# First expert stage in 64x64 tiles, convolution in four banks: a two-layer tower on eight cores

### What does this kernel compute?

```python
x = gelu(patches(x) @ tok_weight + tok_bias)            # 25 columns wide, stride 12
# layer 0
x = x + relu_attention(layernorm(x))
f = layernorm(x)
h1 = relu(einsum("bsd,edh->bseh", f, expert_w1) + expert_b1)     # 6 experts, 64 -> 64
h2 = relu(einsum("bseh,ehf->bsef", h1, expert_w2) + expert_b2)   # 64 -> 64
y = einsum("bsef,efo->bseo", h2, expert_w3) + expert_b3
x = x + sum_of_the_top_two(y, softmax(router(f)))
# layer 1
x = x + latent_attention(layernorm(x))                   # causal softmax, rope
f = layernorm(x)
x = x + f + sum_of_the_top_two(gelu(f @ w1[e] + b1[e]) @ w2[e] + b2[e])   # 8 experts
```

### What was edited?

- The first expert stage multiplies in 64x64 tiles: four products for each pair, one for each combination of expert and image half, each in its own quarter of the array and with its own 64 rows of weights. The two image halves of a pair go to two banks (`apart`); three pairs share the two banks. In the second image half the two experts stand in turned order, so that the bias is added in two activations in the first layer.
- Weights of the first stage are stored without the zero padding (first layer) and without the block diagonal (second layer).
- Each quarter of the convolution has a bank of its own; the images are loaded in halves, and the taps of quarters 1, 2 and 3 are interleaved with other work.
- The small constants are loaded first, on their own.
- In the second expert stage, combine weights and sums of some quarters use attention's banks; the last quarter's sum is formed with tokens on the partitions, without a copy and a turn.
- The orders of work of all engines are rewritten.

```diff
-        conv_bank = [bank(0), bank(1), bank(0), bank(0)]
+        conv_bank = [bank(0), bank(1), bank(2), bank(4)]
...
-        def hidden_bank(i, n):
-            return bank(1) if i == 0 and n < SINGLE else bank(n % 2)
+        def apart(first, k):
+            return psum[:, first:first + 2, k * QCOLS:(k + 1) * QCOLS]
+
+        def hidden_view(i, c, k):
+            n = c * NE[i] + k
+            return apart(0, n % GROUP[i]) if GROUP[i] else both_images(bank(n % 2))
+
+        def group_end(i, c, k):
+            n = c * NE[i] + k
+            return (n // GROUP[i] + 1) * GROUP[i] if GROUP[i] else n + 1
...
+        def combine_bank(i, c):
+            return sa_front if i and c else o_bank
+
+        def sum_bank(i, c):
+            return sa_back if i and c % 2 else o_bank
...
+        GROUP = (NP0, 0)
...
-                load_image(1)
-                load_image(2)
-                load_image(3)
+                load_image(1, 1)
+                for c in (2, 3):
+                    load_image(c, 0)
+                    load_image(c, 1)
...
                 def hidden1(i, c, first, end):
                     for k in range(first, end):
-                        act.wait_ge(h1_done[i], c * NE[i] + k + 1)
-                        act.activation(h1[c][k][:], both_images(hidden_bank(i, c * NE[i] + k)), (ACT.Relu, ACT.Gelu)[i], bias=W[i]["b1"][:, k:k + 1]).then_inc(h1_ready[i], 1)
+                        act.wait_ge(h1_done[i], group_end(i, c, k))
+                        src = hidden_view(i, c, k)
+                        if i == 0:
+                            for s in (0, 1):
+                                ins = act.activation(h1[c][k][:, s, :], src[:, s, :], ACT.Relu, bias=W[0][("b1", "b1_turned")[s]][:, k:k + 1])
+                        else:
+                            ins = act.activation(h1[c][k][:], src, ACT.Gelu, bias=W[1]["b1"][:, k:k + 1])
+                        ins.then_inc(h1_ready[i], 1)
...
                 def hidden2(c, first, end):
                     for k in range(first, end):
-                        act.wait_ge(h2_done, c * NP0 + k + 1)
-                        act.activation(h2[c][k][:], both_images(second_bank[(c * NP0 + k) % 2]), ACT.Relu, bias=W[0]["b2"][:, k:k + 1]).then_inc(h2_ready, 1)
+                        act.wait_ge(h2_done, (c + 1) * NP0)
+                        act.activation(h2[c][k][:], apart(2, k), ACT.Relu, bias=W[0]["b2"][:, k:k + 1]).then_inc(h2_ready, 1)
...
                 def layer1(i, c, first, end):
...
-                        wait(pe, h1_ready[i], n if i == 0 and n < SINGLE else n - 1)
-                        for s in (0, 1):
-                            mm = pe.matmul(both_images(hidden_bank(i, n))[:, s, :], W[i]["w1"][:, s, 2 * k:2 * k + 2, :].rearrange("p e h -> p (e h)"), xt[2 * i + 1][c][:],
-                                           start=True, stop=True)
+                        if not GROUP[i]:
+                            wait(pe, h1_ready[i], n - 1)
+                        elif n % GROUP[i] == 0:
+                            wait(pe, h1_ready[i], n)
+                        dst = hidden_view(i, c, k)
+                        if GROUP[i]:
+                            for e in (0, 1):
+                                for s in (0, 1):
+                                    rows, half = slice(s * D, (s + 1) * D), (e + s) % 2 if i == 0 else e
+                                    mm = pe.matmul(dst[half * D:(half + 1) * D, s, :], W[i]["w1"][rows, 2 * k + e, :], xt[2 * i + 1][c][rows],
+                                                   start=True, stop=True)
+                        else:
+                            for s in (0, 1):
+                                mm = pe.matmul(dst[:, s, :], W[i]["w1"][:, s, 2 * k:2 * k + 2, :].rearrange("p e h -> p (e h)"), xt[2 * i + 1][c][:],
+                                               start=True, stop=True)
                         mm.then_inc(h1_done[i], 1)
...
                 def layer2(c, first, end):
...
                         if k == 0:
-
+                            if c == 0:
+                                pe.wait_ge(stored, 3)
                             wait(pe, hm_ready[0], n)
-                        else:
-                            wait(pe, h2_ready, n - 1)
-                        for s in (0, 1):
-                            mm = pe.matmul(both_images(second_bank[n % 2])[:, s, :], W[0]["w2"][:, k, :], h1[c][k][:, s, :], start=True, stop=True)
+                        for e in (0, 1):
+                            for s in (0, 1):
+                                half = (e + s) % 2
+                                mm = pe.matmul(apart(2, k)[e * D:(e + 1) * D, s, :], W[0]["w2"][half * D:(half + 1) * D, k, e, :],
+                                               h1[c][k][half * D:(half + 1) * D, s, :], start=True, stop=True)
                         mm.then_inc(h2_done, 1)
...
                 def sum_pair(i, c, k):
                     pe.wait_ge(hm_ready[i], c * NE[i] + k + 1)
...
+                    if token_major(i, c):
+                        for b in range(Q):
+                            j, s = divmod(b, 2)
+                            mm = pe.matmul(sum_bank(i, c)[0:L, D * b:D * b + D], last_hidden[i][c][k][:, s, L * j:L * j + L], W[i]["wo"][:, k, :], start=False, stop=(last and b == Q - 1))
...
                 def residual(i, c):
-                    dve.wait_ge(sum_turned[i], c + 1)
+                    if token_major(i, c):
+                        dve.wait_ge(o_done[i], c + 1)
+                        total = images(sum_bank(i, c))
```

More of the change, by code:

```diff
@@ L171, in build @@
         image = [sb(f"image{c}", [128, TAPS, QPAIR, 2, NBLOCK]) for c in range(1, NQ)]
-        early, late = sb("early", [128, width(PACK_EARLY)]), sb("late", [128, width(PACK_LATE)])
+        packs = {"first": PACK_FIRST, "early": PACK_EARLY, "late": PACK_LATE}
+        first, early, late = (sb(n, [128, width(pack)]) for n, pack in packs.items())
         moe_pack = [sb(f"moe_pack{i}", [128, width(p)]) for i, p in enumerate(PACK_MOE)]
-        P = {**views(early, PACK_EARLY), **views(late, PACK_LATE)}
+        P = {**views(first, PACK_FIRST), **views(early, PACK_EARLY), **views(late, PACK_LATE)}
         def tap_weights(t):
@@ L550, in _ @@
                 place_first()
+                gelu(1)
                 place_second()
                 copy_input(0, 0)
+                store(1)
+                ra_copy_v(0)
                 ra_copy_q(0)
-                ra_copy_v(0)
-                gelu(1)
-                store(1)
+                gelu(2)
+                copy_input(1, 0)
                 copy_input(0, 1)
-                gelu(2)
+                store(2)
+                gelu(3)
+                router_hidden(0)
                 ra_copy_q(1)
@@ L592, in _ @@
-                hidden2(1, 0, 1)
-                hidden1(0, 1, 2, 3)
+                router_hidden(2)
+                hidden1(0, 1, 1, 3)
+                hidden2(1, 0, 2)
+                copy_input(2, 0)
+                exponents(2)
+                hidden2(1, 2, 3)
                 copy_combine(0, 1)
-                hidden1(0, 2, 0, 1)
-                exponents(2)
-                hidden2(1, 1, 3)
+                hidden1(0, 2, 0, 2)
                 copy_input(1, 3)
+                copy_qk(0)
@@ L599, in _ @@
+                hidden1(0, 2, 2, 3)
+                weight_of_second(0, 2)
+                copy_sum(0, 1)
                 router_hidden(3)
-                copy_input(2, 0)
-                hidden1(0, 2, 1, 2)
-                weight_of_second(0, 2)
+                raise_(0)
+                sa_copy_v(0)
                 exponents(3)
[L604 to L607, removed]
+                copy_p(0)
+                hidden2(2, 0, 2)
@@ L630, in _ @@
+                weight_of_second(1, 0)
+                hidden1(1, 0, 1, 2)
                 copy_qk(2)
-                copy_sum(0, 3)
+                hidden1(1, 0, 2, 4)
+                copy_input(3, 1)
+                sa_copy_v(2)
                 raise_(2)
-                copy_input(3, 1)
+                copy_input(2, 3)
+                weight_of_second(1, 1)
                 copy_p(2)
-                sa_copy_v(2)
-                weight_of_second(1, 0)
-                hidden1(1, 0, 0, 1)
@@ L869, in sum_bias @@
                     pe.wait_ge(prepared[i], N_PREPARED[i])
-                    for b in ((bo[0],) if i == 0 else (bo[1], bo_third)):
-                        pe.matmul(o_bank[:, 0:QCOLS], b[:], ct[i][c][:], start=(b is not bo_third), stop=False)
+                    if i == 1 and c == 1:
+                        pe.wait_ge(added[2], NQ)
+                    elif i == 1 and c >= 2:
+                        pe.wait_ge(added[3], c - 1)
+                    bank_ = sum_bank(i, c)
+                    for b in ((bo[0],) if i == 0 else (bo[1], bo_third)):
+                        if token_major(i, c):
+                            for j in range(QPAIR):
```

(195 more changed lines are left out.)

494 lines of the change are left out of this document (210 added, 284 removed).

### What does the profiler show before the change?

How to read it: one execution, slowest core, us unless ns; L and a number is a source line. 1 busy time by engine, 2 the same in 40 slices (tenths; PEclk the granted TensorE clock), 3 DMA queues, 4 the chain that set the end, 5 groups by cost and what they waited for, 6 DMA issues and landing times.

```text
span 112.9 us, 2772 instructions; the slowest of 8 cores (109.9 to 112.9 us)
## 1 busy us (share of the span) xinstructions
PE 100.9 (89%) x936; PEld 86.0 (76%) x936; DVE 75.9 (67%) x424; ACT 57.9 (51%) x164; POOL 35.9 (32%) x77
## 2 busy tenths in 40 slices
PE   3949989999999999999999996999799998989930
PEld 3938777886798789898899895985788886858810
DVE  0000051294498999999889896599999899997610
ACT  5000141505288998486487375326858985242610
POOL 8970030037863303043021039816405005000000
PEclk9999999999999999999999999589999999999998
DMA  2989999991000000000000000000000000000100
GB/s 47 260 210 330 300 326 318 335 356 75 3 3 0 0 6 3 0 6 3 0 0 0 6 0 0 0 3 0 6 0 0 0 0 25 14 24 5 30 2 28
DMA packets 1645, 7.68 MB, mean 68 GB/s; under 512 B 152, under 2 KB 608, under 8 KB 1632
## 3 DMA queue, kind: packets, MB, share of 16 engines
q1 hardware_dynamic: 1632, 7.52, 21.5%
HBM read 7.18 MB, written 0.34 MB: 67 GB/s over the span
## 4 chain that ended last, share of the span: by engine, by line
PE 68%; DVE 11%; DMA 6%; ACT 5%; issue 3%; POOL 3%; DVEq 0%; ACTq 0%
PE bank L726 14%; PE bank L819 12%; PE bank L876 6%; DMA head<-head_dram 6%; PE bank L833 5%; PE bank L899 4%; POOL ln L384 3%; PE bank L864 3%; PE bank L767 3%; PE bank L741 2%; PE bank L774 2%; PE bank L906 2%; DVE h L1330 2%; DVE stats L1158 2%; PE bank L753 2%
## 5 line engine op out<-in xcount | busy, mean ns | idle before, releaser
L384 POOL TENSOR_TENSOR ln<-ln,power 82x4 f32<-82x4 f32 x16 | 17.5, 1095 | 52.7 <-DVE ln L1170 52.7
L819 PE MATMUL bank<-xt,moe_pack 128*128 128x164 f32 x112 | 21.3, 314 | 0.0
L1158 DVE BATCH_NORM_STATS2 stats<-h 82x6 f32<-82x64 f32 x64 | 9.6, 209 | 15.6 <-ACT h L462 15.3
L819 PEld LDWEIGHTS bank<-xt,moe_pack 128*128 128x128 f32 x112 | 16.3, 190 | 1.1 <-issue 0.5
L509 ACT ACTIVATE h<-bank,moe_pack 128x328 f32<-128x328 f32 x28 | 14.6, 529 | 4.7 <-PE bank L819 4.7
L1330 DVE TENSOR_TENSOR h<-bank,h 128x328 f32<-128x328 f32 x28 | 13.4, 493 | 1.9 <-PE bank L864 1.8
L726 PE MATMUL bank<-image,head 128*64 128x164 f32 x156 | 12.8, 307 | 0.0
L726 PEld LDWEIGHTS bank<-image,head 128*64 128x64 f32 x156 | 10.1, 136 | 1.1 <-issue 0.7
L876 PE MATMUL bank<-h,moe_pack 128*64 128x164 f32 x112 | 10.0, 312 | 0.0
L467 ACT ACTIVATE xt<-bank 128x164 f32<-128x164 f32 x16 | 4.8, 305 | 9.3 <-PE bank L741 9.2
L1178 DVE TENSOR_TENSOR xn<-xn,ln 82x256 f32<-82x256 f32 x16 | 7.2, 448 | 2.8 <-POOL ln L384 2.3
(11 more groups left out here) (156 smaller groups left out, 212.1 us busy)
## 6 DMA issues: line engine op xcount, KB each, us to landing
image<-image_dram SPq DMA_DIRECT2D x3, 1008.0 KB, 14.4
moe_pack<-moe_dram SPq DMA_DIRECT2D x1, 987.0 KB, 19.2
moe_pack<-moe_dram SPq DMA_DIRECT2D x1, 975.5 KB, 20.9
head<-head_dram SPq DMA_DIRECT2D x1, 728.0 KB, 6.8
head<-head_dram SPq DMA_DIRECT2D x1, 696.0 KB, 8.5
late<-late_dram SPq DMA_DIRECT2D x1, 370.0 KB, 19.4
out_dram<-result SPq DMA_DIRECT2D x4, 82.0 KB
early<-early_dram SPq DMA_DIRECT2D x1, 233.5 KB, 9.5
```

What stands on the lines that cost most here:

```text
L384: pool.tensor_tensor(small_ln[i][c][:, 1, :], small_ln[i][c][:, 2, :], power[0:L, 0:1].broadcast_to([L, Q]), ALU.pow).then_inc(rooted[i], 1)
L819: mm = pe.matmul(both_images(hidden_bank(i, n))[:, s, :], W[i]["w1"][:, s, 2 * k:2 * k + 2, :].rearrange("p e h -> p (e h)"), xt[2 * i + 1 ...
L1158: ins = dve.bn_stats(st[:, b, :], h[c][:, b, :])
```

### What were the times without the change?

| what | value |
| --- | --- |
| time, median of 3 runs (range) | 114.14 us (113.78 to 114.88) |
| profiled execution: time, span of its slowest core | 114.9 us, 112.9 us |
| spans of the eight cores | 109.9 to 112.9 us |
| mean granted TensorE clock of the core shown | 0.981 |
| busy: TensorE, weight loads, VectorE, ScalarE, GpSimd | 100.9, 86.0, 75.9, 57.9, 35.9 us |
| chain that ended last: TensorE, VectorE, DMA, ScalarE | 68%, 11%, 6%, 5% |
| first layer of both expert stages (L819), TensorE | 112 records, 21.3 us busy |
| second layer of the first expert stage (L833), TensorE | 48 records, 8.5 us busy |
| ScalarE activation on 128x328, and on 128x164 (L509, L467) | 529 ns, 305 ns |

### Faster or slower?

New time over old: 0.965, so faster.

The changed kernel takes 110.24 us (median of 4 runs, 109.85 to 110.74) against 114.51 us (113.78 to 115.56) on the same chip: ratio 0.965, 95% interval 0.957 to 0.973. It is faster, by 4.3 us.

What follows compares the result with a forecast made beforehand. The prediction took TensorE as the bound between about 30 and 70 us, VectorE close behind. Counting 4 us from the expert pairs and 0.4 us at the end, 114.1 less 4.4 gave 109.7 us, range 106.5 to 113.4.

Steps and rivals of the forecast that it cites:

- TensorE as the bound: Between about 30 and 70 us TensorE bounds the kernel, busy 19.76 and 19.13 of 20 us, with VectorE close behind.
- A pair at 0.30 us, 24 pairs saving 7.2 us: First expert stage: four 64x64 tiles side by side take about 0.30 us a pair, saving TensorE about 7.2 us.
- VectorE's 4 us of idle time as the cap: From 30 to 70 us VectorE's work stays and it idles only about 4 us, so 4 us of saving count.
- ScalarE's halved activations off the path: ScalarE's bias in two halves adds 12 times about 0.08 us, off the path.
- The last sum, 0.4 us net: At the end, the last quarter loses a 0.32 us copy and 0.43 us turn, partly repaid in smaller products: 0.4 us.
- New orders and banks as zero: Four convolution banks, halved loads and new orders were taken as bringing zero.
- The way to the other side: Tiles in different row halves do not overlap, pairs stay 0.60 us, lowered clock lasts longer: about 115.6 us; slower 0.13.

### Why the total came out as forecast, and the terms did not

The forecast was 109.7 us, 4.4 us less; 110.24 us was measured, 4.3 us less. That the totals agree is luck, as the parts do not. The kernel is faster because TensorE, which bounds most of it, has less to do in the first expert stage and stands idle less later on. On the middle core (the median of the eight cores' spans) it needs 106.5 us instead of 110.75 to 111.05 us. Going back to full 128x128 products in the first expert stage, with everything else kept, costs 2.0 us of this (108.5 us); the remaining 2.3 to 2.5 us are new orders and banks, which the forecast had set to zero.

- **TensorE as the bound: right.** In the kernel with full products a small extra product before each group of pairs put 3.0 us on TensorE and 3.1 us on the end. A second layer that uses only two quarters of the array, each twice, put 1.7 us on TensorE's stretch of expert pairs and 1.7 us on the end.
- **A pair at 0.30 us, 24 pairs saving 7.2 us: this step failed.** The forecast took a pair of experts in four 64x64 products at 0.30 us instead of 0.60 us. All four products do run side by side: a pair that follows another adds 0.28 us, and with only two quarters of the array in use the 12 pairs of the second layer took 7.4 instead of 4.9 us. This agrees with what the Trainium skill states in TensorEngine Tiling (Array Packing), Tiling Modes, that different tiles can load weights and multiply in parallel. But the pairs stand in small groups between products of other shapes. A lone pair mostly takes 0.44 us, and the products before and after it take up to 0.1 us longer. Start to next start, against the same kernel with full products, pairs fell only from 14.4 to 10.0 us, and what stands between them grew from 23.9 to 26.1 us: 2.2 us saved, not 7.2. Of that growth 1.55 us lie next to the pairs and 0.5 us go with a wait for normalised inputs from VectorE. Busy time hid this. By busy time the pairs fell from 17.3 us (8.8 and 8.5) in the kernel before to 10.8 us, by 6.5 us, close to the forecast; busy time is a union of overlapping intervals and does not show what a change of shape does to the neighbour.
- **The change of tile shape as a cost: shown; as the whole of it: not.** Two kernels that differ only in the shape of a small product before each group of full products ended 2.1 us apart, 0.12 us for each of 17 groups. The Trainium skill, TensorEngine Tiling (Array Packing), Tiling Modes, states that a change of tiling mode drains TensorE; the trace agrees, with 0.53 against 0.43 us for the product in front of such a change. The 17 groups of tiles lose more than this by starts: about 0.19 us each inside the group (10.0 us against 24 times 0.28) and 0.09 us in the neighbours. What the rest is was not separated; a lone pair of full products also takes longer than one in a row (0.64 us on the mean, against 0.55 to 0.58 us in rows of two or three).
- **VectorE's 4 us of idle time as the cap: not tested.** The forecast let only 4 of 7.2 us reach the end for that reason. TensorE's stretch of pairs became shorter by 2.2 us, which is under the cap, and this reached the end almost in full (2.0 us). VectorE still had 3.5 us of idle time from 30 to 70 us (17.86 and 18.61 us busy of 20 each). It did take something: the 0.5 us around TensorE's wait for normalised inputs. So the term of 4 us stands where 2.0 us were, because the saving was sized too large.
- **ScalarE's halved activations off the path: not quite.** The chain of the changed kernel runs through them once, for 0.69 and 1.16 us around 48 us, and one took 402 ns on the mean where the forecast had 305. What they cost the end was not measured.
- **The last sum, 0.4 us net: right in size.** Copied and turned again, alone, it costs 0.55 us.
- **New orders and banks as zero: failed.** With full products the changed kernel still needs 2.3 to 2.5 us less than the kernel before. Of this about 0.55 us is the last sum. Most of it shows as less idle time: on one core of each, TensorE's last record ends at 105.7 us before (99.2 busy, 6.5 idle), at 103.3 us with full products (98.6 and 4.7) and at 101.9 us in the changed kernel (96.7 and 5.2). From 70 to 80 us, where TensorE in the kernel before waited twice for normalised inputs (0.35 and 0.58 us), it was busy 8.89 us of 10 before and 9.66 us with the new orders and full products, where more first-layer products of the second stage stand; from 95 to 100 us 4.47 against 5.00 us of 5.
- **Banks and orders belong together.** The second stage's combine weights and sums in attention's banks, with the new last sum but in the old order, brought 0.25 us at most. The new order with one bank again, and the last sum copied and turned, lost 6.7 us. With these banks in the old order, and the combine turns (transposes of the combine weights) moved ahead, the kernel lost 3.4 us against the kernel before, because TensorE then waited for VectorE's routing, three times up to 1.3 us. Which of the other orders bring the remaining 2 us, and what four convolution banks and halved images give, was not separated; up to 30 us TensorE is busy as long as before (27.36 and 27.25 us on one core of each).
- **The way to the other side**, that tiles in different row halves do not overlap and that a lowered clock comes on top, did not happen. They do overlap, and the granted clock of the profile's slowest core stayed at its upper level throughout. The new order without its banks shows that the fear had grounds: there TensorE waits in the last stage, and on the slowest core the granted clock fell to 0.72 on the mean of 90 to 100 us.

### What carries over to other kernels?

Price a change on TensorE by starts, from one instruction to the next and over the whole stretch, not by a group's busy time. Small tiles pay when many products of the same shape stand in a row: here a pair costs 0.44 us alone and 0.28 us in company, and its neighbours up to 0.1 us each, so grouping pairs is the next thing to try; no run here did. A bank that removed a wait was worth something here only in an order of work that had something ready to put in its place.

### What was not expected of the hardware?

A change of tile shape costs the product in front of it too: its time to the next start grew by about 0.1 us (0.53 against 0.43 us) without a dependence between the two. And the first records of the core shown ran at about half speed in the changed kernel: the first 16 records of the convolution took 2.46 us there and 1.33 us before. The granted clock of that core's rows is 1.00 there; another core of the same run, as slow there (2.22 us), was granted 0.50 from 9 to 11 us, the lower level (1.2 GHz). The wait for the first load alone does not explain it: TensorE waited 1.8 us on the core shown and 1.25 us on another that took 2.46 us, but the core shown before had waited 1.6 us, and one with full products 1.78 us, and both took 1.33 us. The cause stays open.
